# A two-layer recurrent tower: layer 1 three steps behind layer 0 instead of two, and its side work dealt out anew

### What is the reference?

```python
idx = jnp.clip(x[..., None] + offsets, 0, INP_SIZE - 1)       # 9 taps
h = jnp.einsum('btkh,ohk->bto', emb[idx], W) + b
# recurrent net on layernorm(h), two layers, 256 steps each:
h_t = jnp.tanh(p_t + h_prev @ W_hh.T)     # p_t = inp @ W_ih.T + b_ih + b_hh
h = h + (h_layer1 @ fc_w.T + fc_b)
# experts on layernorm(h):
logits = tokens @ router_w.T              # softmax, top 2, weights normalised
h_e = gelu(tokens @ w1[e] + b1[e]);  y_e = h_e @ w2[e] + b2[e]
out = tokens + sum_e combine[:, e:e+1] * y_e      # then h + out
```

### What was edited?

- LAG goes from 2 to 3.
- Layer 1's 14 input matmuls for two steps are no longer issued in one slot (w % 4 == 0) but as 5, 4 and 5 in three slots in a row.
- Transposes, convolution, the linear layer, the router, the up and down projections and layer 0's input matmuls change slots on TensorE; the copy of xT and the four Gelus change slots on ScalarE.
- On VectorE the eight weighings of the experts' outputs stand in four slots, two each, and not in eight; the router's operations change slots.
- The first gather copies its row numbers first, as the others do.

```diff
-LAG = CHUNK
+LAG = CHUNK + 1
...
-                first = isinstance(t, int) and t == 0
-                if not first:
-                    nc.gpsimd.tensor_copy(row_now[:], start_row[:, bass.ds(t, 1)])
-                    pool.drain()
+                nc.gpsimd.tensor_copy(row_now[:], start_row[:, bass.ds(t, 1)])
+                pool.drain()
...
-                    if at == (10, 1):
+                    if at == (12, 1):
                         ac.wait_ge(xT_t, t + 1)
                         nc.scalar.copy(xT[:], xT_ps).then_inc(xT_sb, 1)
...
-                    if at in ((11, 0), (11, 1), (12, 0), (12, 1)):
+                    if at in ((10, 1), (11, 0), (11, 1), (12, 0)):
...
-            WEIGH = ((0, 0), (0, 1), (1, 0), (1, 1), (2, 0), (2, 1), (3, 0), (3, 1), (4, 0))
+            WEIGH = ((0, 0), (0, 1), (1, 0), (1, 1), (2, 0))
...
-                    if at == (9, 1):
+                    if at == (10, 0):
                         dve.wait_ge(h_sb, t + 1)
...
-                        if n < EXPERTS:
+                        for e in (2 * n, 2 * n + 1) if n < PAIRS else ():
...
-            def input1(q):
+            def input1(q, a, b):
...
-                for n in range(len(TERMS) + KT):
+                for n in range(a, b):
...
                     if w % 4 == 0:
-                        input1(q)
+                        input1(q, 0, 5)
+                    if w % 4 == 1:
+                        input1(q, 5, 9)
+                    if w % 4 == 2:
+                        input1(q, 9, 14)
...
-                    if w in (1, 2):
+                    if w in (1, 2, 3):
                         turn(w - 1)
-                    if w == 2:
-                        turn(2)
-                    if w == 3:
+                    if w == 4:
                         turn(3).then_inc(win_t, 1)
...
-                    if w == 22:
+                    if w == 27:
                         pe.wait_ge(xT_sb, t + 1)
...
                         input0(0, 0)
+                    if w == 28:
                         input0(0, 1)
...
-                    if w == 17:
+                    if w == 16:
                         pe.wait_ge(x2T_sb, t + 1)
...
-                    if w == 18:
+                    if w == 17:
                         reach(pe, y_sum, EXPERTS * t)
                         up(i, 0)
+                    if w == 18:
                         up(i, 1).then_inc(u_done, 1)
...
-                    if w == 21:
+                    if w == 20:
                         up(i, 3).then_inc(u_done, 1)
-                    if w == (21 if final else 26):
+                    if w == (20 if final else 25):
...
                         down_bias(i)
-                    if w in (26, 27, 29, 30):
-                        g = (26, 27, 29, 30).index(w)
+                    if w in (26, 29, 30, 31):
+                        g = (26, 29, 30, 31).index(w)
```

More of the change, by code:

```diff
@@ L252, in gather @@
                 reach(pool, gathered, 16 * t)
-                first = isinstance(t, int) and t == 0
-                if not first:
-                    nc.gpsimd.tensor_copy(row_now[:], start_row[:, bass.ds(t, 1)])
-                    pool.drain()
+                nc.gpsimd.tensor_copy(row_now[:], start_row[:, bass.ds(t, 1)])
+                pool.drain()
                 pool.indirect_dma_start(out=window[:, 0:WIN], out_offset=None, in_=table,
-                                        in_offset=bass.IndirectOffsetOnAxis(ap=(start_row if first else row_now)[:, 0:1], axis=0)
+                                        in_offset=bass.IndirectOffsetOnAxis(ap=row_now[:, 0:1], axis=0)
                                         ).then_inc(gathered, 16)
@@ L335, in filler @@
                         nc.scalar.activation(rw[:], gap[:], ACT.Tanh, scale=0.5).then_inc(rw_done, 1)
-                    if at in ((11, 0), (11, 1), (12, 0), (12, 1)):
-                        g = ((11, 0), (11, 1), (12, 0), (12, 1)).index(at)
+                    if at in ((10, 1), (11, 0), (11, 1), (12, 0)):
+                        g = ((10, 1), (11, 0), (11, 1), (12, 0)).index(at)
                         if isinstance(i, int) and i == TILES:
@@ L457, in filler @@
                     if at == (9, 0):
+                        waits_apart(dve, (top_done, t + 1))
+                        nc.vector.max_index(top_i[:], top[:], logit_ps).then_inc(index_done, 1)
+                    if at == (9, 1):
+                        dve.wait_ge(index_done, t + 1)
+                        nc.vector.tensor_copy(top_f[:], top_i[:, 0:2]).then_inc(topi_done, 1)
                         reach(dve, rw_done, t)
-                        dve.wait_ge(top_done, t + 1)
                         nc.vector.tensor_tensor(gap[:, 0:1], top[:, 0:1], top[:, 1:2], ALU.subtract)
                         nc.vector.tensor_tensor(gap[:, 1:2], top[:, 1:2], top[:, 0:1], ALU.subtract).then_inc(gap_done, 1)
-                    if at == (10, 0):
-                        waits_apart(dve, (top_done, t + 1))
-                        nc.vector.max_index(top_i[:], top[:], logit_ps).then_inc(index_done, 1)
                     if at == (10, 1):
-                        dve.wait_ge(index_done, t + 1)
-                        nc.vector.tensor_copy(top_f[:], top_i[:, 0:2]).then_inc(topi_done, 1)
-                    if at == (11, 0):
                         dve.wait_ge(rw_done, t + 1)
                         nc.vector.tensor_scalar(share[:], rw[:], 0.5, 0.5, ALU.mult, ALU.add).then_inc(share_done, 1)
-                    if at == (11, 1):
+                    if at == (11, 0):
                         dve.wait_ge(share_done, t + 1)
@@ L475, in filler @@
                         nc.vector.tensor_scalar(c1[:], eno_sb[:], top_f[:, 0:1], share[:, 0:1], ALU.is_equal, ALU.mult)
-                    if at == (12, 1):
+                    if at == (11, 1):
                         nc.vector.tensor_scalar(c2[:], eno_sb[:], top_f[:, 1:2], share[:, 1:2], ALU.is_equal, ALU.mult).then_inc(c12, 1)
-                    if at == (13, 0):
+                    if at == (12, 0):
                         dve.wait_ge(c12, t + 1)
@@ L485, in filler @@
                         last = isinstance(i, int) and i == TILES + 1
-                        if n < EXPERTS:
-                            if n == 0:
+                        for e in (2 * n, 2 * n + 1) if n < PAIRS else ():
+                            if e == 0:
                                 dve.wait_ge(comb_done, t + 1)
@@ L490, in filler @@
                                 dve.wait_ge(y_done, 2 * t + (1 if last else 2))
-                            if n == EXPERTS // 2 and last:
+                            if e == EXPERTS // 2 and last:
                                 dve.wait_ge(y_done, 2 * t + 2)
[L493 to L497, removed]
+                            if e > 1:
+                                dve.wait_ge(y_sum, EXPERTS * t + e - 1)
+                            share_e, total = comb[:, e:e + 1], (y_even, y_odd)[e % 2]
+                            y_e = y_at(i - 1, e // 2)[:, (e % 2) * D:(e % 2 + 1) * D]
+                            if e == 1:
                                 ins = nc.vector.tensor_scalar(total[:], y_e, share_e, None, ALU.mult)
                             else:
-                                ins = nc.vector.scalar_tensor_tensor(total[:], y_e, share_e, hx[:] if n == 0 else total[:], ALU.mult, ALU.add)
+                                ins = nc.vector.scalar_tensor_tensor(total[:], y_e, share_e, hx[:] if e == 0 else total[:], ALU.mult, ALU.add)
                             ins.then_inc(y_sum, 1)
-                        else:
+                        if n == PAIRS:
                             dve.wait_ge(y_sum, EXPERTS * (t + 1))
@@ L538, in _ @@
             KEEP_FIRST = 7
-            KEEP_APART = {(-1, 13): 16, (-1, 20): 4, (TILES, 7): 20, (TILES, 14): 4, (TILES, 21): 4}
+            KEEP_APART = {(-1, 13): 16, (-1, 21): 4, (TILES, 8): 20, (TILES, 14): 4, (TILES, 20): 4}
             KEEP_START = 64
@@ L642, in filler @@
                         pe.wait_ge(split_in, 1)
-                        pe.wait_ge(split1, 1)
                         pe.wait_ge(rows_moved, 16 * 2 * PARTS)
                     if w % 4 == 0:
-                        input1(q)
+                        input1(q, 0, 5)
[3 more added lines that the diff above has]
+                        input1(q, 9, 14)
+                    if w == 6 and isinstance(i, int) and i == 0:
+                        pe.wait_ge(split1, 1)
                 if has["l0"]:
@@ L668, in filler @@
                         conv(0)
+                    if w == 11:
                         conv(1)
-                    if w == 11:
+                    if w == 12:
                         pe.wait_ge(win_sb, 3 * t + 3)
@@ L674, in filler @@
                         conv(3).then_inc(conv_done, 1)
-                    if w == 20:
+                    if w == 21:
                         pe.wait_ge(xn_done, t + 1)
```

(6 more changed lines are left out.)

### What does the profiler show before the change?

The page is one execution under the profiler, slowest core; times in us unless marked ns, Lnnn a source line. Parts: engine busy times, 40 slices in busy tenths (PEclk is TensorE's granted clock), DMA queues, the critical chain, the costliest instruction groups (busy, mean ns, idle before and its releaser), DMA issues.

```text
span 401.8 us, 21903 instructions
## 1 busy us (share of the span) xinstructions
PE 367.8 (92%) x8849; PEld 328.0 (82%) x8849; DVE 314.6 (78%) x1971; ACT 126.7 (32%) x690; POOL 61.3 (15%) x154
## 2 busy tenths in 40 slices
PE   8888999999999999999999999999999999999884
PEld 7776888888788888878888887888888788887773
DVE  5476778888787888878788887878888787888774
ACT  2122333333333333333333333333333333332221
POOL 2310301212030111203021120302112030010101
PEclk9899999999999999999999999999999999999999
DMA  5210101001010100001010000101000010000000
GB/s 145 94 33 3 33 4 34 5 8 32 2 33 0 33 0 7 26 0 33 0 33 0 8 25 0 33 0 33 0 11 21 0 33 0 7 3 3 7 2 9
DMA packets 6663, 7.57 MB, mean 19 GB/s; under 512 B 4321, under 2 KB 5346, under 8 KB 6626
## 3 DMA queue, kind: packets, MB, share of 16 engines
q0 software_dynamic: 1280, 4.72, 4.1%
q1 hardware_dynamic: 4546, 2.09, 2.0%
q10 hardware_dynamic: 800, 0.23, 0.2%
HBM read 6.51 MB, written 0.52 MB: 18 GB/s over the span
## 4 chain that ended last, share of the span: by engine, by line
PE 50%; DVE 29%; ACT 10%; issue 6%; DMA 3%; POOL 0%; POOLq 0%; DVEq 0%; ACTq 0%
PE pre L577 27%; DVE pre L409 12%; ACT hid L304 9%; DVE hid L420 8%; DVE hid L423 7%; PE pre L595 4%; PE pre L583 4%; PE bank_a L605 4%; PE bank_u L631 3%; PE bank_u L618 2%; PE bank_u L627 1%; PE bank_f L614 1%; PE bank_t L610 1%; DMA window<-in_table,row_now 1%; DMA window<-in_table,start_row 1%
## 5 line engine op out<-in xcount | busy, mean ns | idle before, releaser
L577 PE MATMUL pre<-hid,whh 128*128 128x48 bf16 (+1 forms) x6144 | 234.9, 183 | 21.2 <-DVE hid L423 9.1
L577 PEld LDWEIGHTS pre<-hid,whh 128*128 128x128 bf16 x6144 | 195.4, 97 | 55.1 <-DVE hid L423 38.1
L304 ACT ACTIVATE hid<-pre 128x16 f32<-128x16 f32 x512 | 93.9, 183 | 254.7 <-DVE pre L409 251.8
L420 DVE TENSOR_TENSOR hid<-hid 128x16 f32<-128x16 f32 x512 | 90.2, 176 | 53.8 <-ACT hid L304 40.5
L409 DVE TENSOR_REDUCE pre<-pre 128x16 f32<-128x48 f32 x512 | 110.3, 216 | 10.1 <-PE pre L577 8.6
L423 DVE TENSOR_TENSOR hid<-hid 128x16 f32<-128x16 f32 x512 | 88.4, 173 | 8.9
L595 PE MATMUL pre<-hid,wih_sb 128*128 128x48 bf16 x1536 | 59.1, 184 | 0.1
L595 PEld LDWEIGHTS pre<-hid,wih_sb 128*128 128x128 bf16 x1536 | 48.0, 97 | 0.2 <-DVE hid L423 0.2
L605 PE MATMUL bank_a<-conv_sb,winT 128*128 128x64 f32 x160 | 29.7, 286 | 0.1
L255 POOL COPY row_now<-start_row 128x1 uint32 (+1 forms) x15 | 2.8, 186 | 157.4 <-PE bank_t L610 157.4
L631 PE MATMUL bank_u<-w_sb,act 128*128 128x128 f32 x120 | 26.8, 305 | 0.0
(11 more groups left out here) (91 smaller groups left out, 286.9 us busy)
## 6 DMA issues: line engine op xcount, KB each, us to landing
whh<-in_whh SPq DMA_DIRECT2D x2, 256.0 KB, 2.9
w_sb<-in_w SPq DMA_DIRECT2D x2, 256.0 KB, 3.3
out<-o_sb SPq DMA_DIRECT2D x16, 32.0 KB, 1.9
wih_sb<-in_wih SPq DMA_DIRECT2D x1, 256.0 KB, 3.1
window<-in_table,row_now POOLq DMA_INDIRECT x15, 3.7
conv_sb<-in_conv_w ACTq DMA_DIRECT2D x1, 160.0 KB, 3.1
wih_sb<-in_wih SPq DMA_DIRECT2D x1, 128.0 KB
id_sb<-in_ident ACTq DMA_DIRECT2D x1, 64.0 KB, 2.1
```

The source lines that it names most:

```text
L304: nc.scalar.activation(hid[l][:, :, 0, home(l, slot), :], z[l][place(l, slot)[0]], ACT.Tanh).then_inc(tanh_done[l], 1)
L420: nc.vector.tensor_tensor(h[:, :, 1, :], h[:, :, 0, :], hi(h[:, :, 0, :]), ALU.subtract).then_inc(rest_done[l], 1)
L577: last = mm(dst, w, moving, start=False, stop=(k == KT - 1 and p == PARTS - 1), skip_group_check=True)
```

### How fast was the old version?

| | |
|---|---|
| measured, median of 3 runs | 403.58 us (402.56 to 404.35) |
| profiled execution, its own time | 403.58 us |
| span of the profile | 401.8 us |
| granted TensorE clock, mean | 0.994 |
| TensorE busy | 367.8 us (92%) |
| VectorE busy | 314.6 us (78%) |
| ScalarE busy | 126.7 us (32%) |
| GpSimd busy | 61.3 us (15%) |

### Did it help?

New time over old: 1.0145, so slower.

The changed kernel takes 409.61 us, the median of four runs (409.48 to 410.55), against 403.97 us for the kernel before in the same comparison (402.56 to 405.38). The ratio is 1.0145, with a 95% interval of 1.0105 to 1.0184: 5.6 us slower.

The account below looks back on a forecast made before the run. Bound by a loop of about 1.41 us per time step; some 15 periods of +0.58 us give +8.7, with the ends together about +9.5, so 413 us expected, range 407 to 417.5; slower given 0.85.

Parts of the forecast that it names:

- a loop of 1.41 us for each time step: Steady stage: the loop through both layers and the in-order VectorE, about 1.41 us, bounds it, not summed TensorE work.
- two gaps for TensorE's side work: TensorE: about 0.55 us for fillers behind layer 0's matmuls; behind layer 1's a filler of 0.27 just fits.
- two weighings to a slot: VectorE: doubled weighings overrun about 0.15 in two slots, 0.05 in two more: +0.4 us, 0.30 counted.
- the waits for the transposed xn and for the last Gelu: Steady stage: relieved xn wait 0.14 us; last Gelu's 0.26 shrinks to some 0.09; part of 0.37 per period.
- an up projection moved to the long gap: TensorE: one up projection relieved by 0.06 us, part of the 0.37 per period.
- the overflows on TensorE: Short gaps: four input matmuls, about 0.10 us, with their fillers overflow every second one: +0.65 us per 16-step period.
- The ends: Kernel's start and tail: extra layer 1 step +1.4 us, 0.5 returned by weighings, first gather's copy some 0.3.
- The strongest way to the other side: Steady stage: layers' loops shift, absorbing overflows, doubled weighings hidden; 399.2 us; faster by over 0.5% given 0.08.

### Why was the prediction right?

- **What bounds the steady stage.** The prediction named a loop of 1.41 us for each time step, whose two gaps for TensorE's side work are unequal: room for about 0.55 us of other matmuls behind layer 0's and for 0.26 behind layer 1's. This held. Steps without an overflow (side work longer than its gap) measure 1.410 to 1.417 us before and after, and a step of layer 1 alone 1.41. TensorE shows 91 to 92% busy in both kernels, which didn't decide anything.
- **The main cause: input matmuls in the short gap.** The change puts four of layer 1's 14 input matmuls, 0.10 us, behind layer 1's recurrent matmuls, where the gap was full. With the 14 dealt out as 7 and 7 over the slots behind layer 0's matmuls, and nothing else altered, the kernel took 402.98 us instead of 409.61. This one placement costs 6.6 us, more than the whole slowdown of 5.6. Of the eight short gaps of a period that hold the four matmuls, six grew. In step 10 the four stand alone and fit (the gap is 0.56 us), and in step 0, with one weighing to a slot, the gap is 0.65 with and without them, since VectorE is late there by itself.
- **The second cause: two weighings to a slot.** VectorE works in order, so the second weighing delays the split that waits for tanh. With one weighing to a slot the kernel took 406.18 us, 3.4 less; steps 0 and 1 lost 0.31 us together, 0.19 and 0.12. The prediction counted 0.30: 0.15 twice and 0.05 twice, less 0.10 that hides behind TensorE. What hides are the two of layer 1, where reduction to split takes 0.51 us against 0.47 and no step grows for it. The Trainium skill, "TensorE: Matmul & The Clock Gate", in its section on the architectural detail of the array, calls the queues of ScalarE and VectorE strictly first in, first out. The trace agrees: in the doubled slot layer 0's split starts 0.19 us behind the second weighing and 0.59 behind its reduction, where it starts 0.47 behind it with one weighing in the slot.
- **What the change gives back.** The prediction counted 0.37 us in each period for the waits for the transposed xn and for the last Gelu, and for an up projection moved to the long gap. The steps concerned measure -0.34 together (-0.06, -0.11 and -0.23, and +0.06 at the slot of the down projection's bias). The wait for the last Gelu vanished whole, where 0.09 were expected to stay; the bias took 0.06 of that back. With both costs undone the kernel took 399.09 us, 1.3% under the kernel before.
- **Mis-sized: the overflows on TensorE.** The prediction had +0.65 us in a period: 0.11 three times, 0.16, 0.11 and 0.05. Measured are 0.09, 0.09, 0.09, 0.14, 0.10 and 0.01, together 0.52. The last is another delay that runs beside one that was there. The short gap of step 15 did grow with its down projection, from 0.56 to 0.62. But the next reduction of layer 0, at the head of the next period, came 0.55 us behind its matmuls before and comes 0.49 behind them now, so counted from reduction to reduction almost nothing is left.
- **Missing: a stall that the new delay hides.** Step 7 took 1.528 us before and 1.444 after. Before, VectorE's second split of layer 1 took 0.25 us there and not 0.17, and layer 1's matmuls, which wait for it, started 0.93 behind layer 0's and not 0.84. It overlapped GpSimd's hx, which starts when VectorE's xn is done. In all six traces this split ends 0.35 us behind the start of hx (0.32 long) whenever it begins 0.09 to 0.19 behind it, and in the kernels before and after no split that overlaps nothing on GpSimd took 0.19 us or more, of over 1,300 between 60 and 370 us. So the trace points to GpSimd's operation, though no run moved it. In the kernel after TensorE holds layer 0 back by 0.09 in the step before, but not xn and hx, and the split, which starts that much later beside hx, isn't stretched: only one of the two delays counts. When the input matmuls leave the short gap, step 7 is back at 1.532. So of the 0.50 us that the edit should have won in a period, 0.42 were left.
- **The sum.** For a period +0.58 us were predicted and +0.41 measured, over some 15 periods 2.6 us too much. The ends were put at +1.2: one step of layer 1 alone at 1.4, which measured 1.47, a later first gather at 0.3, and 0.5 back in the tail, where it is 0.36 (0.19 of it with one weighing to a slot as well). Setting the lag to 3 in the kernel before, with nothing else, took 2.1 us more and left its period at 23.39: the extra step is 1.41, and the tail, part of which ran at the lower clock in its profile, was 1.1 longer. In the first gather's chain the copy of the row numbers costs 0.35 us (GpSimd's gather starts at 4.31 instead of 3.96), of which 0.19 reach the first reduction. The two profiles also differ by 1 us in their first period with layer 0 (23.87 before, 22.81 after), where the kernel before had the lower clock for a part (below); that is why the spans differ by 6.2 and not by about 7. The measured times show the same: of 25 runs of the kernel before, the eight with a mean granted clock of 0.998 or more took 402.5 to 403.1 us, and the three such runs of the kernel after 409.5 to 409.6, some 6.9 us more. So a part of the distance between the expected 9.5 and the measured 5.6 is the clock, and not the sum. The result, 409.61, lies in the range 407 to 417.5, below the expected 413.
- **The strongest way to the other side** was that the two layers' loops shift against each other and take up the overflows. They don't in the steps that grew. VectorE runs layer 0's reduction between the two splits of layer 1, and layer 1's matmuls wait for the second split, so a late layer 0 makes layer 1 as late. In steps 2, 4 and 6 the gap behind layer 0's matmuls is 0.84 to 0.85 before and after, and nothing absorbs the 0.10.

### What carries over to other kernels?

In a kernel bound by the latency of a loop, look at the gaps between the links, not at the busy share: the start of one group of recurrent matmuls to the start of the next tells how much room a slot has. Cutting a lump into equal pieces spreads it over unequal gaps, and here an uncut 0.31 us in the long gap cost nothing where it stood alone and 0.06 beside a transpose (a gap of 0.90 against 0.84), while 0.10 in the short one cost nearly its full length wherever another operation already filled the gap and no other engine was late. The price of a moved operation is the overflow of its new slot, less any stall that the new delay covers. Give each engine's slots a budget of their own, since VectorE's slots overflowed by one weighing in the same kernel.

### What did the runs show of the hardware?

TensorE's granted clock near the start and near the end differs from execution to execution. The stretches from 12 to 16 us and 16 to 20 us, of before, after and the run with one weighing to a slot, in that order (stretch, its length, busy time and count of PE, PEld, DVE, ACT and POOL, granted clock, DMA share, GB/s):

```profile
12.00:16.00 4.00, 3.01 (x37) 2.60 (x38) 2.17 (x6) 0.45 (x2) 0.47 (x2) 0.79 0.37 114
16.00:20.00 4.00, 3.86 (x77) 3.46 (x74) 1.72 (x10) 1.13 (x6) 1.19 (x2) 0.78 0.00 0
```

```profile
12.00:16.00 4.00, 2.70 (x45) 2.40 (x46) 2.21 (x7) 0.45 (x2) 0.65 (x2) 1.00 0.51 180
16.00:20.00 4.00, 3.46 (x84) 3.11 (x82) 1.79 (x10) 1.18 (x7) 1.28 (x2) 1.00 0.00 0
```

```profile
12.00:16.00 4.00, 2.63 (x33) 2.28 (x34) 2.17 (x6) 0.45 (x2) 0.77 (x2) 0.89 0.50 173
16.00:20.00 4.00, 4.00 (x73) 3.87 (x72) 1.33 (x7) 0.90 (x4) 0.32 (x2) 0.68 0.00 0
```

The means of 0.79 and 0.68 are a part of the stretch at 1.2 GHz and the rest at 2.4. TensorE had waited 1.21 us for VectorE's xn and then 0.2 to 0.3 us for the second gather. It did so in the kernel after too, where the clock stayed up. The third kernel and the kernel after issue the same work in this period, since the weighings begin two periods later, and yet it took 23.70 us in the one and 22.81 in the other; the kernel before had 23.87. So about 1 us of a single profile is this clock, a fifth of the effect studied. Whether a change makes the fall likelier isn't shown: the kernel before with the lag alone had a mean clock of 0.989 to 0.996 in all ten runs, the kernel before 0.998 or more in eight of 25. The same happened at the end of the run with the lag alone, where the first two up projections took 0.75 us in the chain of waits and 0.55 in the chains of before and after, and its tail 12.62 us against 11.54. The Trainium skill, "TensorE: Matmul & The Clock Gate", in its part on the clock gate, says that the number of matmuls at the lower clock at a kernel's start varies between runs of one kernel. The two traces with the same work in that period differ likewise, here in a fall that comes later. Differences of a microsecond are better read from the mean period, which was 23.381 us in the kernel before and 23.388 with the larger lag alone, than from two spans.

A second reading is the overlap of VectorE and GpSimd: a split on VectorE of 0.17 us takes 0.25 when it starts 0.09 us behind GpSimd's 128x64 hx, and 0.17 when it starts 0.18 behind it. A reduction on VectorE beside the same hx, which reads PSUM, keeps its 0.22. This was seen in the traces and not tried out by a run.
